# The prologue of a fused attention and expert kernel: GpSimd's fills, the order of Q and K, and how the stacks are issued

**Profile.** The page is one execution under the profiler, slowest core; times in us unless marked ns, Lnnn a source line. Parts: engine busy times, 40 slices in busy tenths (PEclk is TensorE's granted clock), DMA queues, the critical chain, the costliest instruction groups (busy, mean ns, idle before and its releaser), DMA issues. The chain is left out here.

```text
span 675.6 us, 17363 instructions
## 1 busy us (share of the span) xinstructions
PE 554.7 (82%) x5898; PEld 452.7 (67%) x5899; DVE 477.6 (71%) x1376; ACT 333.3 (49%) x725; POOL 382.6 (57%) x387
## 2 busy tenths in 40 slices
PE   1788999999999999999999999999999706049890
PEld 0446696968778696968677786969688606039780
DVE  7677788796978788787969787887875484004562
ACT  1444656465565656464655656564645223026450
POOL 8006666767676666767676666667678250722344
PEclk9767999999999999999999999999999855559995
DMA  4424234150505133240405051331400040654430
GB/s 116 94 59 95 53 80 95 30 108 26 121 0 129 27 94 71 59 105 16 106 24 121 5 125 43 79 84 45 95 19 26 1 127 1 247 163 150 156 121 14
DMA packets 36274, 52.83 MB, mean 78 GB/s; under 512 B 4192, under 2 KB 24195, under 8 KB 36240
## 3 DMA queue, kind: packets, MB, share of 16 engines
q1 hardware_dynamic: 34704, 49.21, 29.4%
q0 software_dynamic: 1536, 3.19, 1.3%
HBM read 12.66 MB, written 6.90 MB: 29 GB/s over the span
## 5 line engine op out<-in xcount | busy, mean ns | idle before, releaser
L348 POOL TENSOR_TENSOR probs_lo<-probs 128x1024 f16<-128x1024 f32 (+2 forms) x250 | 279.5, 1151 | 5.3
L529 ACT ACTIVATE probs<-banks 128x512 f32<-128x512 f32 (+3 forms) x384 | 173.4, 490 | 134.6 <-PE banks L605 130.4
L591 PE MATMUL banks<-K,T 128*128 128x512 f32 (+3 forms) x384 | 148.6, 418 | 12.8 <-DVE mx_half L413 10.8
L343 POOL TENSOR_SCALAR_AFFINE_SELECT probs<-probs 128x512 f32<-128x512 f32 x64 | 41.2, 644 | 190.1 <-ACT probs L529 190.1
L603 PE MATMUL banks<-T,K 128*128 128x512 f32 (+3 forms) x384 | 145.8, 388 | 1.0 <-DMA T<-ml 1.0
L413 DVE CUSTOM_DVE_ANT_0 junk<-banks,mask_rows 128x512 bf16<-128x512 f32 (+3 forms) x256 | 119.9, 487 | 15.4 <-PE banks L591 12.9
L605 PE MATMUL banks<-T,K 128*128 128x512 f32 (+3 forms) x384 | 129.9, 347 | 0.0
L620 PE MATMUL banks<-v_hi,probs 128*128 128x65 bf16 x1152 | 113.1, 195 | 3.4 <-DVE probs_lo L486 3.4
L622 PE MATMUL banks<-v_lo,probs 128*128 128x64 f16 x1152 | 112.5, 194 | 0.0
L620 PEld LDWEIGHTS banks<-v_hi,probs 128*128 128x128 bf16 x1152 | 104.9, 98 | 11.1 <-issue 7.4
L624 PE MATMUL banks<-v_hi,probs_lo 128*128 128x65 bf16 x1152 | 112.1, 193 | 0.0
(11 more groups left out here) (133 smaller groups left out, 757.8 us busy)
## 6 DMA issues: line engine op xcount, KB each, us to landing
T<-q_lo SPq DMA_DIRECT2D x32, 256.0 KB, 3.8
T<-T SPq DMA_DIRECT2D x32, 256.0 KB, 4.8
K<-K SPq DMA_DIRECT2D x32, 256.0 KB, 5.0
w_now<-weights SPq DMA_DIRECT2D x24, 322.0 KB, 2.7
xs_rows<-blank SPq DMA_DIRECT2D x8, 390.0 KB, 2.7
W<-in_L_attn_W_qkv_dram SPq DMA_DIRECT2D x16, 192.0 KB, 4.1
weights<-in_L_ffn_W_dram SPq DMA_DIRECT2D x8, 256.0 KB, 2.6
aux<-xs_rows SPq DMA_DIRECT2D x1, 1584.0 KB, 8.0
```

The source lines that it names most:

```text
L348: pool.tensor_tensor(probs_lo[:, s, part], probs[:, s, part], probs_hi[:, s, part], ALU.subtract).then_inc(s_plo, 1)
L529: act.activation(probs[:, s, OFF[j] + c:OFF[j] + c + w], ps_s[:, n % RING_S, 0:w], ACT.Exp, scale=SCALE).then_inc(s_exp, 1)
L591: pe.matmul(ps_m[:, n % RING_M, 0:w], T1[:, b, s, P * i:P * i + P], K1[:, b, s, c:c + w], start=True, stop=True).then_inc(full["M"], 1)
```

**Starting point.**

| what | value |
|---|---|
| median of three runs | 676.11 us |
| the profiled execution: its own time | 677.3 us |
| the profiled execution: its span | 675.6 us |
| busy, TensorE matmul (PE) | 554.7 us, 82% |
| busy, TensorE weight load (PEld) | 452.7 us, 67% |
| busy, VectorE (DVE) | 477.6 us, 71% |
| busy, GpSimd (POOL) | 382.6 us, 57% |
| busy, ScalarE (ACT) | 333.3 us, 49% |
| mean granted TensorE clock | 0.922 of full speed |
| PE busy in 0 to 10 us, in 10 to 15, in 40 to 45 | 0.00, 1.61, 5.00 us |

**Task.**

```python
def _L0_attn_ref(inputs, W_qkv, W_out):
    qkv = inputs @ W_qkv
    q, k, v = jnp.split(qkv, 3, axis=-1)
    ...
    score = jnp.einsum('bihd,bjhd->bijh', q, k) / D ** 0.5
    mask = jnp.tril(jnp.ones((l, l), dtype=score.dtype))[None, :, :, None]
    masked_score = score * mask + 1e+30 * (mask - 1.0)
    wmat = jax.nn.softmax(masked_score, axis=2)
    out = jnp.einsum('bijh,bjhd->bihd', wmat, v).reshape(b, l, H * D)
    return out @ W_out
...
x = L0_attn_inputs
x = x + _layernorm(_L0_attn_ref(_layernorm(x, axis=-1), L0_attn_W_qkv, L0_attn_W_out), axis=-1)
x = x + _layernorm(_L0_ffn_ref(_layernorm(x, axis=-1), ...), axis=-1)
```

**Modification.** On GpSimd, only the identity and the ones in K2 (now on all 64 other partitions, so that its fill with zeros goes) are written at the start; the fills of mask_rows, mx_half, v_hi's column of ones, blank and y_acc wait for the first sequence's normalisation. T2's zeros are written by VectorE, in half the size, ahead of its statistics. In the prologue K's chunks are projected ahead of Q's. The stacking DMAs are split into low Q rows, high Q rows and K rows, each counted by a semaphore per head, and the maxima of a head wait for that head's low Q rows and K rows (the second head's also for all high Q rows). In the prologue the stacks are issued as K head 0, low Q head 0, K head 1, low Q head 1, high Q. A one-column exponential on ScalarE is added at the prologue's end.

```diff
+FIRST_CHUNKS = (2, 3, 0, 1)
...
 def stack_q(u, b):
     sp.wait_ge(freed["Q"], 4 * u + 2)
     for s in range(2):
-        (o0, o1), (t0, t1) = OWN[s], OTHER[s]
-        sp.dma_start(T1[t0:t1, b, s, :]..., q_lo[o0:o1, :]...).then_inc(s_q_stacked, 16)
-        sp.dma_start(T2[o0:o1, b, s, :]..., T1[o0:o1, b, s, :]...).then_inc(s_q_stacked, 16)
+        q_low_rows(b, s)
+    for s in range(2):
+        q_high_rows(b, s)
...
-stack_q(0, 0)
-stack_k(0, 0)
+sp.wait_ge(s_hi, 2)
+k_rows(0, 0)
+sp.wait_ge(freed["Q"], 4)
+q_low_rows(0, 0)
+k_rows(0, 1)
+q_low_rows(0, 1)
+for s in range(2):
+    q_high_rows(0, s)
+sp.wait_ge(s_zero, 2)
 max_rows(0, 0, 0)
...
 # GpSimd, after the identity
-pool.memset(T2[:].bitcast(F32), 0.0).then_inc(s_const, 1)
-pool.memset(y_acc[:], 0.0).then_inc(s_const, 1)
-link(pool.memset(K2[:].bitcast(F32), 0.0))
 for s in range(2):
-    pool.memset(K2[t0:t0 + 2, :, s, :].bitcast(F32), 1.0).then_inc(s_const, 1)
+    pool.memset(K2[t0:t1, :, s, :].bitcast(F32), 1.0).then_inc(s_ones, 1)
...
+pool.wait_ge(s_xn, IT)
 # mask_rows, mx_half, v_hi, blank
...
+pool.memset(y_acc[:], 0.0).then_inc(s_const, 1)
...
 # VectorE, ahead of the statistics
+for s in range(2):
+    t0, t1 = OTHER[s]
+    dve.memset(T2[t0:t1, :, s, :].bitcast(F32), 0.0).then_inc(s_zero, 1)
...
 # ScalarE, ahead of the loop
+act.activation(keep_exp[:], identf[:, 0:1], ACT.Exp).then_inc(s_keep_exp, 1)
...
 # TensorE
 def max_scores(g, u, b, s, n):
     if n == 0:
-        pe.wait_ge(s_q_stacked, 64 * u + 64)
-        pe.wait_ge(s_k_stacked, 32 * u + 32)
+        pe.wait_ge(s_qlo_stacked[s], 16 * u + 16)
+        pe.wait_ge(s_k_stacked[s], 16 * u + 16)
+        if s == 1:
+            for t in range(2):
+                pe.wait_ge(s_qhi_stacked[t], 16 * u + 16)
...
-for i in range(4):
+for i in FIRST_CHUNKS:
     bank, use = RING["pro"][(0, "Q", i)]
     wait_bank(use, 0)
-    project(0, 0, i, bank)
+    project(0, 0, i, bank, first=True)
```

More of the change, by code:

```diff
@@ L83, in ring_uses @@
             if k in RING_KINDS]
+FIRST_CHUNKS = (2, 3, 0, 1)
 def ring_plan():
-    pro = [((0, "Q", i), ("Q", 0, i + 1)) for i in range(4)] + [((0, "V", i), ("V", 0, i + 1)) for i in range(2)]
+    pro = [((0, "Q", i), ("Q", 0, n + 1)) for n, i in enumerate(FIRST_CHUNKS)] + [((0, "V", i), ("V", 0, i + 1)) for i in range(2)]
     pro += [((0, "R", 0), ("R", 0, 1))]
@@ L148, in build @@
         s_x = [sem(f"s_x{b}") for b in range(2)]
+        s_ident = sem("s_ident")
         s_const = sem("s_const")
@@ L154, in build @@
         s_xn = sem("s_xn")
+        s_zero = sem("s_zero")
+        s_ones = sem("s_ones")
         s_xt_full = sem("s_xt_full")
@@ L162, in build @@
         s_hi = sem("s_hi")
-        s_q_stacked = sem("s_q_stacked")
-        s_k_stacked = sem("s_k_stacked")
+        s_qlo_stacked = [sem(f"s_qlo_stacked{s}") for s in range(2)]
+        s_qhi_stacked = [sem(f"s_qhi_stacked{s}") for s in range(2)]
+        s_k_stacked = [sem(f"s_k_stacked{s}") for s in range(2)]
         s_v1 = sem("s_v1")
@@ L176, in build @@
         s_rec = sem("s_rec")
+        s_keep_exp = sem("s_keep_exp")
         RW = 2 * D + 4
@@ L206, in build @@
             mx = sbm("mx", [P, 2, IT])
+            keep_exp = sbm("keep_exp", [P, 1])
             mh = sbm("mh", [IT, 2, P], F32R)
@@ L244, in _, with q_low_rows, q_high_rows, k_rows @@
                              wout_d.rearrange("(p r) n -> r p n", r=P)).then_inc(s_wout, 16)
+                def q_low_rows(b, s):
+                    (o0, o1), (t0, t1) = OWN[s], OTHER[s]
+                    sp.dma_start(T1[t0:t1, b, s, :].bitcast(F32), q_lo[o0:o1, :].bitcast(F32)).then_inc(s_qlo_stacked[s], 16)
+                def q_high_rows(b, s):
+                    o0, o1 = OWN[s]
+                    sp.dma_start(T2[o0:o1, b, s, :].bitcast(F32), T1[o0:o1, b, s, :].bitcast(F32)).then_inc(s_qhi_stacked[s], 16)
+                def k_rows(b, s):
+                    (o0, o1), (t0, t1) = OWN[s], OTHER[s]
+                    sp.dma_start(K1[t0:t1, b, s, :].bitcast(F32), K1[o0:o1, b, s, :].bitcast(F32)).then_inc(s_k_stacked[s], 16)
                 def stack_q(u, b):
@@ L249, in stack_q @@
                     for s in range(2):
-                        (o0, o1), (t0, t1) = OWN[s], OTHER[s]
-                        sp.dma_start(T1[t0:t1, b, s, :].bitcast(F32), q_lo[o0:o1, :].bitcast(F32)).then_inc(s_q_stacked, 16)
-                        sp.dma_start(T2[o0:o1, b, s, :].bitcast(F32), T1[o0:o1, b, s, :].bitcast(F32)).then_inc(s_q_stacked, 16)
+                        q_low_rows(b, s)
+                    for s in range(2):
+                        q_high_rows(b, s)
                 def stack_k(u, b):
@@ L257, in stack_k @@
                     for s in range(2):
-                        (o0, o1), (t0, t1) = OWN[s], OTHER[s]
-                        sp.dma_start(K1[t0:t1, b, s, :].bitcast(F32), K1[o0:o1, b, s, :].bitcast(F32)).then_inc(s_k_stacked, 16)
+                        k_rows(b, s)
                 def max_rows(g, b, s):
@@ L267, in max_rows @@
                             "o (t i) -> o t i", i=P), part[:, s, :].bitcast(F32)).then_inc(s_m_rows, 16)
-                stack_q(0, 0)
-                stack_k(0, 0)
+                sp.wait_ge(s_hi, 2)
[7 more added lines that the diff above has]
+                sp.wait_ge(s_zero, 2)
                 max_rows(0, 0, 0)
-                sp.wait_ge(s_const, 9)
+                sp.wait_ge(s_const, 5)
                 sp.dma_start(weights[:, :, F + FT:], b2_d.partition_broadcast(P)).then_inc(s_weights, 16)
@@ L313, in _ @@
                 pool.affine_select(out=identf[:], in_=identf[:], compare_op=ALU.not_equal, fill=1.0, base=0,
-                                   pattern=[[-1, P]], channel_multiplier=1).then_inc(s_const, 1)
-                pool.memset(T2[:].bitcast(F32), 0.0).then_inc(s_const, 1)
-                pool.memset(y_acc[:], 0.0).then_inc(s_const, 1)
-                link(pool.memset(K2[:].bitcast(F32), 0.0))
+                                   pattern=[[-1, P]], channel_multiplier=1).then_inc(s_ident, 1)
+                pool.wait_ge(s_ident, 1)
                 for s in range(2):
-                    t0 = OTHER[s][0]
-                    pool.memset(K2[t0:t0 + 2, :, s, :].bitcast(F32), 1.0).then_inc(s_const, 1)
-                    pool.wait_ge(s_const, 4 + s)
+                    t0, t1 = OTHER[s]
+                    pool.memset(K2[t0:t1, :, s, :].bitcast(F32), 1.0).then_inc(s_ones, 1)
+                    pool.wait_ge(s_ones, s + 1)
+                pool.wait_ge(s_xn, IT)
+                link(pool.memset(mask_rows[:], 0.0))
+                pool.affine_select(out=mask_rows[:, 512 - P:], in_=mask_rows[:, 512 - P:], compare_op=ALU.is_ge, fill=NEG,
+                                   base=0, pattern=[[-1, P]], channel_multiplier=1).then_inc(s_const, 1)
                 pool.memset(mx_half[:], -3.0e38).then_inc(s_const, 1)
-                link(pool.memset(mask_rows[:], 0.0))
+                pool.memset(v_hi[:, :, :, :, DH:], 1.0).then_inc(s_const, 1)
                 link(pool.memset(blank[:], 0.0))
                 pool.memset(blank[:, 2 * D + 1:2 * D + 2], float(NT * P)).then_inc(s_const, 1)
-                pool.affine_select(out=mask_rows[:, 512 - P:], in_=mask_rows[:, 512 - P:], compare_op=ALU.is_ge, fill=NEG,
-                                   base=0, pattern=[[-1, P]], channel_multiplier=1).then_inc(s_const, 1)
-                pool.memset(v_hi[:, :, :, :, DH:], 1.0).then_inc(s_const, 1)
+                pool.memset(y_acc[:], 0.0).then_inc(s_const, 1)
                 def p_low(g, s, k, tiles=None):
@@ L385, in _, with q_low @@
                                           ALU.subtract, ALU.mult).then_inc(s_xn, 1)
-                dve.wait_ge(s_const, 9)
-                def q_low(u, b, i, bank):
-                    dve.wait_ge(s_hi, 4 * u + i + 1)
+                def q_low(u, b, i, bank, n):
+                    dve.wait_ge(s_hi, 4 * u + n + 1)
                     c = 512 * (i % 2)
@@ L443, in accumulate @@
                                       ALU.add).then_inc(freed["Y"], 1)
-                for i in range(4):
-                    q_low(0, 0, i, RING["pro"][(0, "Q", i)][0])
+                for n_, i in enumerate(FIRST_CHUNKS):
+                    q_low(0, 0, i, RING["pro"][(0, "Q", i)][0], n_)
                 for i in range(2):
                     v_low(0, 0, i, RING["pro"][(0, "V", i)][0])
+                dve.wait_ge(s_const, 5)
                 for i in range(NM):
@@ L471, in body @@
                             if i == 0:
-                                dve.wait_ge(s_q_stacked, 64 * u1)
-                            q_low(u1, b1, i, bank)
+                                for s in range(2):
+                                    dve.wait_ge(s_qlo_stacked[s], 16 * u1)
+                            q_low(u1, b1, i, bank, i)
                         if kind == "V":
@@ L509, in _, with q_high @@
                         tokens_turned(0)
-                def q_high(u, b, i, bank):
```

(19 more changed lines are left out.)

**After the run.** Change in run time: -0.95%.

The changed kernel takes 670.1 us (median of five runs, 669.66 to 671.0), against 676.73 us for the kernel before, timed beside it (five runs, 675.07 to 678.23). The ratio is 0.9905, with a 95% interval from 0.9885 to 0.9926: 6.6 us less.

What follows compares the result with a forecast made beforehand. The prediction took the first 45 us to run serially, their opening bound by VectorE. Its terms, 5.5 - 1.2 + 1.4 = 5.7 us, came off 676.1 us to give 670.4 us, in a range of 667.8 to 674.0.

Steps and rivals of the forecast that it cites:

- The main cause: Start of the prologue: GpSimd fills hold up VectorE's first variance add (3.32 us against 0.17) and eight normalising steps (4.50 against 2.14).
- What was removed: First half of the normalisation: taking GpSimd's fills away saves 3.15 + 2.36 = 5.5 us, on which every later prologue step hangs.
- What comes back: Prologue: collisions from GpSimd's fill of ones, VectorE's filling of half of T2, and y_acc's fill at the second variance add cost 1.2 us.
- The wait for the stacks: Before the first product of maxima: TensorE's 1.55 us wait for the stacking of K nearly goes, worth 1.4 us.
- The early table load: At the first scores: the exponential's table load moves off them, counted as nothing.
- Nothing in the loop gives back: Steady loop: it gives back none of the 5.7 us won, as no step there is tied to absolute time.
- The strongest way to the other side: Loop: two more TensorE waits in each of 16 groups, 0.24 us each, take 7.7 us, ending at 678 us; no separate chance.

**Why the prediction was right, and where its terms were off.**

Three events serve as marks here: the first low part (VectorE's first subtraction out of PSUM, which gives the low half of Q or K), the first maxima (TensorE's first product for the row maxima), and the selections (GpSimd's masking of probs in the loop).

**The main cause was named rightly.** The forecast was that GpSimd's fills had held up VectorE's normalisation, and that moving them would bring most of the gain. With the fills alone moved the kernel took 672.1 us where the kernel before took 677.2, a gain of 5.1 us. With everything but the fills it took 674.56 us, a gain of 2.6 us. Beside a fill the variance add takes 3.24 to 3.32 us, and ends within 0.03 us of the fill; without one it takes 0.17 us. Delaying the single fill of y_acc took another such add from 1.16 us to 0.17. The prologue is one chain, so the shift travels on: with the fills alone moved it is 3.90 us at the first low part, and 4.67 us at the loop's last selection.

The Trainium skill, "SBUF — State Buffer", section "Who interferes with whom", says that VectorE and GpSimd share a pair of ports, which whoever issues first holds for the whole instruction, and that tensor_scalar is among the VectorE operations that can want it. The traces agree: the add waits out the fill to its end, and of the eight normalising steps beside the next two fills one took 1.90 us, where their median is 0.34. The section also says that a VectorE instruction with one SBUF input at most, outside the two-port modes, does not contend. There too the traces agree: VectorE's own first fill ran from 1.28 to 3.04 us and GpSimd's from 1.58 to about 3.4, so neither waited for the end of the other; the statistics took 1.64 and 1.65 us beside large fills, and 1.57 to 1.64 us without one.

**What was removed, 5.5 us, held.** At the end of the first normalisation the changed kernel is 4.88 us earlier: 3.15 for the add and 2.36 for the eight steps, less 0.70 for the statistics' later start, and 0.08 because the statistics are a little shorter.

**What comes back was set too low: 1.2 us, measured 1.7.** The term stood for all collisions of the fills that stay or move. VectorE's own fills delay the statistics by 0.70 us, and y_acc's fill lengthens the second variance add by 0.99.

**The wait for the stacks was set too high in the prologue: 1.4 us, measured 0.9.** The forecast was that TensorE's wait of 1.55 us for K's rows ahead of the first maxima would nearly go. From the first low part to the first maxima the kernel before takes 12.20 us, that with only the fills moved 12.23, the changed one 11.31, and that with all but the fills 11.29. The wait did go to nothing. But less of it was to be had: with only the fills moved, Q still first and the old stacks, it was 1.03 us and no longer 1.55, because the third projection (the third of the four chunks of Q and K) took longer there and TensorE's own work ended nearer to the DMA. The same slower projection is in the kernel with all but the fills, whose fourth low part ended at 28.09 us instead of 27.46 (last section). Which part of the 0.9 us is the order of K and Q, and which the stacks by head, was not tried apart. These terms give 5.5 + 0.1 - 1.7 + 0.9 = 4.8 us, which is what the first maxima show (4.79).

**The early table load, counted as nothing, is next to nothing.** Without it the kernel took 670.22 us, against 670.1 with it; in the traces the difference is 0.27 us at the loop's end.

**"Nothing in the loop gives back" held nearly.** The strongest way to the other side was that 32 more waits on TensorE would each cost 0.24 us, 7.7 us in all. From the third selection to the last the gain falls from 6.26 to 5.87 us, by 0.39 us; with only the fills moved, and the loop's waits as before, it falls by 0.19. So the new waits cost a few tenths at most, and that way is closed.

**What the forecast did not have** is that the split stacks also pay once in the loop. Between the first and the third selection the kernel before has TensorE wait 0.49 us for the stacking of K. The same matmuls in the timeline of the kernel before, and then of the changed one:

```profile
57.84 1.51 PE L591 MATMUL banks<-K,T 128*128 128x512 f32 x3 [0.49 <-DMA K<-K]
```

```profile
52.05 1.48 PE L627 MATMUL banks<-K,T 128*128 128x512 f32 x3
```

The changed kernel has no such wait there, and neither have the three other kernels with the split stacks. From the first selection to the third these three take 15.70 to 15.78 us and the changed kernel 15.55, where the kernel before takes 16.27; TensorE is busy for 13.15 to 13.38 us of it in all five, at a granted clock of 0.78 to 0.79. So this wait is some 0.5 of the 0.72 us that the changed kernel wins there.

The rest of the 6.6 us is not explained. Between the first maxima and the first selection the changed kernel wins 0.75 us, the three others with the split stacks 0.18 to 0.34, and that with only the fills moved loses 0.28. From the last selection to the end of the span, in a tail of scattered DMAs that no edit touches, another 0.73 us come in, and 0.17 to 1.43 us in the other four. Both rest on one execution of each kernel, and I did not follow them. They roughly make up for the two mis-sized terms. So the agreement of the sum, 5.7 us forecast against 6.6 measured, is partly luck; the agreement on the cause is not. That 670.4 us lies still nearer to 670.1 is luck too: the sum started from 676.1 us, and beside the changed kernel the kernel before took 676.73.

**What to carry to other kernels.**

Look for a tiny VectorE operation whose time varies twentyfold between two uses, and at what GpSimd runs where it ends. Here a large fill cost 0.1 us at most beside the statistics or the subtractions out of PSUM, and up to 3.15 us beside a single tensor_scalar. Order such fills by the time of first use, and put the large ones where VectorE does work of the first kind. When a wait goes away, measure the gain from a common event before it to one behind it: part of it may have been slack for a step that now ends last.

**What the runs showed of the hardware that was not expected.**

The first is the clock early in the loop. GpSimd's first and third selection, in the timeline of the kernel before, and then of that with only the fills moved:

```profile
53.89 0.64 POOL L343 TENSOR_SCALAR_AFFINE_SELECT probs<-probs 128x512 f32<-128x512 f32 x1 [38.38 <-ACT probs L529]
...
70.16 0.64 POOL L343 TENSOR_SCALAR_AFFINE_SELECT probs<-probs 128x512 f32<-128x512 f32 x1 [5.96 <-ACT probs L529]
```

```profile
50.30 0.64 POOL L346 TENSOR_SCALAR_AFFINE_SELECT probs<-probs 128x512 f32<-128x512 f32 x1 [36.58 <-ACT probs L534]
...
65.30 0.63 POOL L346 TENSOR_SCALAR_AFFINE_SELECT probs<-probs 128x512 f32<-128x512 f32 x1 [4.69 <-ACT probs L534]
```

The same code takes 16.27 us in the one and 15.00 us in the other. The windows between them, of the kernel before and then of the other (stretch; busy us and instructions of PE, PEld, DVE, ACT and POOL; granted clock; DMA share and GB/s):

```profile
56.00:60.00 4.00, 2.65 (x9) 1.69 (x9) 2.30 (x6) 0.55 (x2) 4.00 (x4) 0.70 0.26 38
60.00:64.00 4.00, 4.00 (x15) 3.47 (x15) 2.40 (x8) 0.85 (x2) 3.92 (x6) 0.50 0.16 61
64.00:68.00 4.00, 4.00 (x49) 3.50 (x48) 1.97 (x5) 3.06 (x6) 0.21 (x1) 0.95 0.00 0
```

```profile
52.00:56.00 4.00, 2.17 (x10) 1.35 (x10) 2.87 (x7) 0.55 (x2) 4.00 (x4) 0.92 0.23 41
56.00:60.00 4.00, 4.00 (x20) 3.75 (x20) 2.40 (x7) 1.31 (x3) 3.92 (x5) 0.65 0.27 66
60.00:64.00 4.00, 4.00 (x50) 3.50 (x49) 2.44 (x8) 2.87 (x6) 0.61 (x2) 1.00 0.00 0
```

In both, TensorE has idled for 2.22 us on VectorE's last maximum just before. In the kernel before the clock is then at its lower level (0.50, 1.2 GHz) for a whole stretch in which TensorE is busy throughout; in the other it is back at 1.00 sooner. From the first selection to the third TensorE runs 95 matmuls in both, is busy for 13.36 us at a mean granted clock of 0.79 in the kernel before, and for 12.03 us at 0.89 in the other. This is the 1.27 us, to within 0.1. So a shift of the prologue can also move where a slow stretch falls on the loop, in this kernel to its profit. In the changed kernel the clock over the same stretch is 0.78 and TensorE busy for 13.15 us, so it won little there by the clock. These are single executions; that the shift is what moved the slow stretch was not tested by itself.

The second is that the clock's column does not tell all of it. The third projection starts at 21.66 us in the kernel before and in that with all but the fills alike. The timeline of the first, then of the second:

```profile
21.66 1.13 PE L576 MATMUL banks<-xnT,W 128*128 128x512 f32 x2 [1.43 <-DVE q_lo L397]
22.82 1.20 ACT L516 ACTIVATE K<-banks 64x512 fp32r<-64x512 f32 x2 [1.36 <-PE banks L576]
```

```profile
21.66 3.78 PE L609 MATMUL banks<-xnT,W 128*128 128x512 f32 x4 [1.38 <-DVE K L427]
...
23.77 1.20 ACT L547 ACTIVATE T<-banks 64x512 fp32r<-64x512 f32 x2 [2.26 <-PE banks L609]
```

ScalarE can copy its result 1.16 us after its start in the first and only 2.11 us after it in the second. With only the fills moved, Q still first, it is 2.09 us (17.76 to 19.85), so the order of Q and K does not make it. The granted clock at that projection, of the kernel before, of that with all but the fills, and of that with only the fills moved:

```profile
20.00:22.50 2.50, 1.07 (x3) 0.30 (x2) 2.44 (x6) 1.18 (x2) 0.00 (x0) 1.00 0.01 3
```

```profile
20.00:22.50 2.50, 1.12 (x2) 0.50 (x2) 2.44 (x6) 1.18 (x2) 0.00 (x0) 1.00 0.01 3
```

```profile
17.50:20.00 2.50, 2.24 (x3) 1.10 (x4) 1.58 (x3) 0.15 (x1) 0.00 (x0) 0.56 0.00 0
```

The column reads 1.00 in both of the first two, though one projection takes nearly twice as long as the other. In the third kernel, whose projection takes 2.09 us, it reads 0.56, close to the lower level. So the slow projection is most likely one at the lower clock in both, and the column does not show that in the kernel with all but the fills, where it reads 1.00 up to 27.5 us. This is inferred from the equal times. Why the clock should be lower in these two kernels and not in the kernel before stays open. The difference is about the 0.5 us by which the gain of the new stacks in the prologue fell short of 1.4.
